# Superposition: norms and the sum over the four modes on GpSimd, weighted amplitudes written in place

## The chip, the cores and the metric

The kernel runs on one core of a Trainium2 chip, as one program. The metric is the device time of one execution in microseconds (us), as a median of several runs. Times inside the profile are counted from the start of its span. The engines are named as the profile names them: PE is TensorE, PEld its weight loads, DVE is VectorE, ACT is ScalarE, POOL is GpSimd, SP is SyncE.

## The reference, cut to what matters

A recommendation tower: 1024 samples, each with four "modes" of 512 complex amplitudes. Two encoders make the real and imaginary parts, an attention over the four modes mixes them, a complex matrix per mode gives `R` and `I`, and then the four modes are superposed. This last step is what is changed:

```python
phase = jnp.arctan2(Ii * Rj - Ri * Ij, Ri * Rj + Ii * Ij)
f = jnp.cos(phase) * strength[..., None]
sup_r = jnp.einsum('bijd,bjd->bd', f, R)
sup_i = jnp.einsum('bijd,bjd->bd', f, I)
norm = jnp.sqrt(jnp.sum(sup_r ** 2 + sup_i ** 2, axis=-1, keepdims=True) + 1e-08)
...
mr = sup_r @ meas_Mr.T - sup_i @ meas_Mi.T
mi = sup_r @ meas_Mi.T + sup_i @ meas_Mr.T
amp = jnp.sqrt(mr ** 2 + mi ** 2)
out = jax.nn.gelu(_ln(amp @ post_W.T + post_b, post_g, post_be), approximate=False)
```

The kernel takes no arctangent: the cosine of the angle between two modes follows from the squared length of the sum of the two amplitudes, each brought to length 1.

## The kernel before

Everything is float32; each matrix product is made as three products of high and low parts (`high_low_products`, lines 22 to 24). The program has three blocks with a barrier between them: `encoders`, `attend_and_project` and `top`. The change is in the second. There the order of the work on each engine is written out by hand, and the engines wait for each other through semaphores only.

The samples are 8 tiles of 128. A tile's amplitudes, `z`, are written to memory (`z_scratch`) by the projections and read back for the superposition in **units**: unit v is half the 512 positions of tile v // 2, so there are 16 units, numbers 0 to 15. A unit's amplitudes are 128 partitions x (4 modes x 2 parts x 256) in one of three slots of `z` (`SLOTS`). The load of unit v + 3 waits until unit v has been summed (`unit_done`). One unit runs so:

- ACT squares the amplitudes (`squares`, line 1343).
- DVE adds the two squares of each mode (`norms`, line 1836, 128x1024).
- ACT takes the reciprocal root and its square (`inverse`, lines 1347 and 1348).
- DVE refines it, makes the amplitudes of length 1 in `u`, and adds them in six pairs (`pairs`, lines 1840 to 1849).
- ACT squares the pairs (line 1352), DVE adds the two parts (`distances`, line 1856), ACT starts the weights (`open_weights`, lines 1356 and 1360), DVE completes them in eight small instructions (`close_weights`, line 1864).
- DVE multiplies the amplitudes by the weights into `u` (line 1870, 128x2048) and adds the four modes in two steps (line 1872, 128x1024; line 1875, 128x512, into `total`): `add_up`.
- When both units of a tile are summed, ACT squares `total` with a running sum (`lengths`, line 1372), PE transposes it (`sup_turn`, line 2161), and ACT and DVE copy the result out of PSUM as high and low parts (`columns`, line 1382; `columns_low`, line 1883). From these PE makes the measurement products (`measure`).

A unit is cut into four **pieces** on ACT and on DVE (`piece(i)`, unit i // 4, part i % 4), and the units overlap: on DVE the pieces of unit v are `pairs(v + 1)`, then `norms(v + 2)` and `close_weights(v)`, then `add_up(v)`, then `distances(v + 1)`.

The pieces are spread over three stretches of the program. The first 22, up to the middle of unit 5, stand beside the output projection of the attention for the second half of the samples (`attn`, `turn`; DVE's part there is `turn_low`, line 1781, which takes one input from PSUM). The next 10 stand beside the products with the modes' matrices (`plane_products`; DVE's part is `low`, `sum_a`, `real`, `imag`). Units 8 to 15 come after these, beside the measurement of the tiles already done (`out_sums`, line 1917, and `amplitudes_low`, line 1922, one input from PSUM). Then the block ends and `top` begins.

POOL has work earlier in the same block (sums of the attention's weighted values, lines 1642 and 1646; sums and differences of matrices, lines 1678 and 1681), and none after 2165 us.

Of the kernel before, what the change touches and what calls it, by code (L numbers as in the profile page):

```python
# [8 lines left out]
ALU = mybir.AluOpType  # L9
# [3 lines left out]
P = 128  # L13
# [670 lines left out]
def attend_and_project(nc, s_scr, w_qkv, b_qk, w_out, wo_high, wo_low, rows, spare, b_v, b_o, w_int, identity, o_scr, a_scr,  # L684
# [3 lines left out]
    MODS, HALVES = s_scr.shape[:2]  # L688
    BT = s_scr.shape[-1] // P
    HG, _, ENC, KB, COLS = w_qkv.shape  # L690
    TILES = HALVES * BT
    D = 64
    HPG = COLS // 3 // D
    QK = 2 * HPG * D
    HD = HPG * D
    PIECES = ENC * KB
    RAW = 4
    PARTS = ENC + 1
# [15 lines left out]
    HALF_U = SUPS // HALVES  # L714
    SLOTS = 3
# [31 lines left out]
    def last_of(v):  # L747
        return HALF_U * (v // HALF_U + 1)
# [9 lines left out]
    with ExitStack() as ctx:  # L758
        def over(kb, name, shape, dt, extra=0):

            with ExitStack() as here:
                if kb or extra:
                    here.enter_context(nc.sbuf_tensor(f"{name}_below", [P, kb * 256 + extra // 4], F32))
                return here.enter_context(nc.sbuf_tensor(name, shape, dt))

        def sem(name):
            return ctx.enter_context(nc.semaphore(name))
# [7 lines left out]
        v = over(92, "att_v", [P, VBUF, ENC, MODS, HD], F32)  # L775
# [32 lines left out]
        total = over(0, "pos_total", [P, ENC, N512], F32)  # L808
        cols = over(4, "pos_cols", [P, 2, ENC * KB, P], F32R)
        sq = over(12, "pos_sq", [P, MODS, ENC, HD], F32)  # L810
        norm = over(20, "pos_norm", [P, MODS, HD], F32)
        inv = over(24, "pos_inv", [P, MODS, HD], F32)
        inv_sq = over(28, "pos_inv_sq", [P, MODS, HD], F32)
        u = over(32, "pos_u", [P, MODS, ENC, HD], F32)
        z = over(40, "pos_z", [P, SLOTS, MODS, ENC, HD], F32)
        both = over(64, "pos_both", [P, NPAIR, ENC, HD], F32)
        apart = over(76, "pos_apart", [P, NPAIR, HD], F32)
        weight = over(82, "pos_weight", [P, MODS, HD], F32)
# [72 lines left out]
        projected = sem("att_projected")  # L891
# [9 lines left out]
        pair_added = sem("att_pair_added")  # L901
# [1 line left out]
        dve_summed = sem("att_dve_summed")  # L903
        o_stored = [sem(f"att_o_stored_{n}") for n in range(MODS)]
        eps_set = sem("att_eps_set")
        steps = sem("att_steps")
        vec = sem("att_vec")

        consts_set = sem("pos_consts_set")
# [24 lines left out]
        squared = sem("pos_squared")  # L934
        normed = sem("pos_normed")
        inverted = sem("pos_inverted")
        paired = sem("pos_paired")
        pair_squared = sem("pos_pair_squared")
        pair_summed = sem("pos_pair_summed")
        opened = sem("pos_opened")  # L940
        unit_done = sem("pos_unit_done")
        length_done = sem("pos_length_done")
        sup_turned = sem("pos_sup_turned")
# [22 lines left out]

        @block.sync
        def _(sp):
            def hold(semaphore, value):
                sp.wait_ge(semaphore, value)  # L970
                sp.sem_inc(steps, 1)

            for x in range(2):
                sp.dma_start(prod[x * BIASES:(x + 1) * BIASES].rearrange("p x d -> p (x d)")[:, 0:QK],
                             b_qk.rearrange("g e c -> (g e) c")).then_inc(consts_ld, 16)
# [6 lines left out]
            for i in range(2, STEPS):  # L982
                U, n = divmod(i, MODS)
                T = U % TILES
                hold(projected, (i - 1) * PARTS)
                if U == BT and n == MODS - 1:

                    for done, count in zip(last_stored, LAST_STORES):
                        sp.wait_ge(done, count)
                sp.dma_start(s_cols[:, n % 2].bitcast(F32).rearrange("p x e k b -> p (x e k) b"),  # L990
                             s_scr[n, T // BT, :, :, :, :, T % BT * P:(T % BT + 1) * P]
                             .rearrange("p x e k b -> p (x e k) b")).then_inc(s_ld[n % 2], 16)
                if n == MODS - 1 and 2 <= U < 2 + MODS:
                    sp.dma_start(ws_scr[U - 2, :, 0], w_int[U - 2, :, 0]).then_inc(ws_copied, 16)
                if n == MODS - 1 and 6 <= U < 6 + ENC:
                    sp.dma_start(wm_scr[U - 6], w_meas[:, U - 6]).then_inc(meas_copied, 16)
# [614 lines left out]
        def _(pool):  # L1611
# [59 lines left out]
            for S in range(MODS):  # L1671
# [8 lines left out]
                pool.wait_ge(ws_stored, 32 * S + 16)  # L1680
                nc.gpsimd.tensor_tensor(w_sum[:], w_both[:, 1], w_both[:, 0], ALU.subtract).then_inc(w_summed, 1)

        @block.vector
        def _(dve):
            own = [0]

            def then(ins):

                ins.then_inc(vec, 1)
                own[0] += 1  # L1690
                dve.wait_ge(vec, own[0])
# [139 lines left out]
                    nc.vector.tensor_tensor(z_rows[H][:, tau % 3, 1], z_rows[H][:, tau % 3, 1],  # L1831
                                            banks[:, tau % 3 * 2], ALU.add).then_inc(imag_out, 1)

            def norms(v):
                dve.wait_ge(squared, v + 1)
                nc.vector.tensor_tensor(norm[:], sq[:, :, 0], sq[:, :, 1], ALU.add).then_inc(normed, 1)

            def pairs(v):
                dve.wait_ge(inverted, v + 1)
                then(nc.vector.scalar_tensor_tensor(inv_sq[:], inv_sq[:], -0.5, norm[:], ALU.mult, ALU.mult))  # L1840
                then(nc.vector.scalar_tensor_tensor(inv[:], inv_sq[:], 1.5, inv[:], ALU.add, ALU.mult))
                for e in range(ENC):
                    ins = nc.vector.scalar_tensor_tensor(u[:, :, e], z[:, v % SLOTS, :, e], NUDGE, inv[:],
                                                         ALU.add, ALU.mult)
                then(ins)
                at = 0
                for i in range(MODS - 1):
                    n = MODS - 1 - i
                    ins = nc.vector.tensor_tensor(both[:, at:at + n], u[:, i + 1:MODS],
                                                  u[:, i:i + 1].to_broadcast([P, n, ENC, HD]), ALU.add)  # L1850
                    at += n
                ins.then_inc(paired, 1)

            def distances(v):
                dve.wait_ge(pair_squared, v + 1)
                nc.vector.tensor_tensor(apart[:], both[:, :, 0], both[:, :, 1], ALU.add).then_inc(pair_summed, 1)
# [10 lines left out]
                    then(ins)  # L1867

            def add_up(v):
                then(nc.vector.tensor_tensor(u[:], z[:, v % SLOTS],  # L1870
                                             weight[:].unsqueeze(2).to_broadcast([P, MODS, ENC, HD]), ALU.mult))
                then(nc.vector.tensor_tensor(u[:, 0:2], u[:, 0:2], u[:, 2:4], ALU.add))
                if v % 2 == 0 and v >= 2:
                    dve.wait_ge(sup_turned, v)
                nc.vector.tensor_tensor(total[:, :, v % 2 * HD:(v % 2 + 1) * HD], u[:, 0], u[:, 1], ALU.add
                                        ).then_inc(unit_done, 1)

            def columns_low(t):
                keep = t >= KEPT
                out = kept_cols(t) if keep else cols  # L1880
                for e in range(ENC):
                    dve.wait_ge(high_done, 2 * t + e + 1)
                    nc.vector.tensor_tensor(
                        out[:, 1, e * KB:(e + 1) * KB], sup_banks(t)[:, e].rearrange("p (k q) -> p k q", q=P),
                        out[:, 0, e * KB:(e + 1) * KB].bitcast(F32), ALU.subtract).then_inc(low_done, 1)

            def piece(i):
                v, q = divmod(i, 4)
                last = last_of(v)
                t = v // 2 - 1  # L1890
                if q == 0:
                    if v + 1 < last:
                        pairs(v + 1)
                    if v % 2 and t >= 0:
                        columns_low(t)
                elif q == 1:
                    if v + 2 < last:
                        norms(v + 2)
                    close_weights(v)
                elif q == 2:  # L1900
                    add_up(v)
                elif v + 1 < last:
                    distances(v + 1)
# [92 lines left out]
            for pair in range(HALF_P):  # L1996
                if pair + 1 < HALF_P:
                    sum_a(pair + 1)
                    low(pair + 1, 0)
                else:  # L2000
                    turn_low(HALF_H)
                real(pair)
                if pair + 1 < HALF_P:
                    low(pair + 1, 1)
                else:
                    norms(0)
                imag(pair)
                if pair + 1 < HALF_P:
                    low(pair + 1, 2)
            dve.wait_ge(a_low_done, PLANES * HALF_P)  # L2010
            pairs(0)
            norms(1)
            turn_low(HALF_H + 1)
            for slot in range(3):
                dve.wait_ge(z_stored[slot], stores_until(2 * HALF_P - 1, slot))
# [13 lines left out]
            for pair in range(HALF_P, PAIRS):  # L2029
                if pair + 1 < PAIRS:  # L2030
                    sum_a(pair + 1)
                for i in shares(1, pair - HALF_P):
                    piece(i)
                if pair + 1 < PAIRS:
                    low(pair + 1, 0)
                real(pair)
                if pair + 1 < PAIRS:
                    low(pair + 1, 1)
                else:
                    norms(HALF_U)  # L2040
                imag(pair)
                if pair + 1 < PAIRS:
                    low(pair + 1, 2)
            pairs(HALF_U)
            norms(HALF_U + 1)
            distances(HALF_U)
            for i in range(4 * HALF_U, 4 * SUPS):
                piece(i)
# [536 lines left out]
```

## Time and profile before

| | |
|---|---|
| median of 3 runs | 2765.0 us (2764.95 to 2765.42) |
| the profiled execution | 2761.8 us, its span 2759.7 us |
| PE busy | 2558.1 us, 93% |
| DVE busy | 2152.6 us, 78% |
| ACT busy | 1398.8 us, 51% |
| POOL busy | 513.7 us, 19% |

The shares are means over very different stretches. The units of the superposition lie between 2186 us and 2653 us; the rows below are read from stretches of that part.

### The profile page before, as it was taken

To read this page: it belongs to the slowest core of one execution; us is meant where nothing else is said; L and a number is where in the kernel's file an instruction comes from. 1 tells how busy PE (TensorE), PEld (TensorE's weight loads), DVE (VectorE), ACT (ScalarE), POOL (GpSimd) and SP (SyncE) were. 2 spreads that over 40 slices of the span, in tenths; PEclk is the share of its full clock that TensorE was granted. 3 is DMA by queue.
4 is the path that set the end of the run, shared out by engine and by line. 5 is a ranking of instruction groups with operands and counts; after the bars stand their busy time and mean duration, and the time that the engine had idled before them with its cause. 6 is when DMAs were issued, how large, how long until landed. Compare 5 with 4: busy or idle time off the path is not lost. (4 is left out here: it accounts for less than half of the span.)

```text
span 2759.7 us, 31972 instructions
## 1 busy us (share of the span) xinstructions
PE 2558.1 (93%) x12456; PEld 2156.7 (78%) x12456; DVE 2152.6 (78%) x2114; ACT 1398.8 (51%) x2298; POOL 513.7 (19%) x260
## 2 busy tenths in 40 slices
PE   8999999999999999999799999999799967993568
PEld 6888888888888888888688888888678856873566
DVE  6786775778787785778468989999967799979955
ACT  3322446334323346434227777777864477546641
POOL 6000000000000000000116776777632100000000
PEclk9999999999999999999899999999899988996789
DMA  8676653466967553566646664555557636653200
GB/s 300 221 260 231 228 204 108 184 228 245 361 247 273 204 223 108 193 227 243 217 122 180 180 193 144 153 153 157 176 211 267 231 131 221 229 205 129 84 35 0
DMA packets 293833, 531.66 MB, mean 193 GB/s; under 512 B 15450, under 2 KB 191770, under 8 KB 284723
## 3 DMA queue, kind: packets, MB, share of 16 engines
q1 hardware_dynamic: 248754, 450.25, 47.2%
q10 hardware_dynamic: 43712, 79.18, 8.1%
q8 instruction: 98, 1.61, 0.2%
q0 software_dynamic: 1216, 0.20, 0.1%
q14 instruction: 53, 0.43, 0.1%
HBM read 431.00 MB, written 104.86 MB: 194 GB/s over the span
## 5 line engine op out<-in xcount | busy, mean ns | idle before, releaser
L336 ACT CAST enc_w_high<-enc_raw 128x1024 fp32r<-128x1024 f32 x238 | 249.9, 1050 | 742.3 <-PE enc_banks L24 706.4
L485 DVE TENSOR_TENSOR enc_w_low<-enc_raw,enc_w_high 128x1024 fp32r<-128x1024 f32 x238 | 291.0, 1223 | 279.7 <-ACT enc_w_high L336 279.2
L22 PE MATMUL enc_banks<-enc_a_high,enc_w_high 128*128 128x512 f32 x1008 | 393.1, 390 | 0.0
L24 PE MATMUL enc_banks<-enc_a_high,enc_w_low 128*128 128x512 f32 x1008 | 392.3, 389 | 0.0
L23 PE MATMUL enc_banks<-enc_a_low,enc_w_high 128*128 128x512 f32 x1008 | 392.1, 389 | 0.0
L22 PE MATMUL enc_banks<-enc_w_high,enc_a_high 128*128 128x512 f32 x896 | 350.5, 391 | 14.8 <-DVE enc_w_low L485 11.9
L24 PE MATMUL enc_banks<-enc_w_high,enc_a_low 128*128 128x512 f32 x896 | 349.6, 390 | 0.0
L23 PE MATMUL enc_banks<-enc_w_low,enc_a_high 128*128 128x512 f32 x896 | 349.5, 390 | 0.0
L1239 ACT ACTIVATE att_pv<-att_v,att_wts 128x128 f32<-128x128 f32 x976 | 292.7, 398 | 0.6 <-POOL att_wv_low L1617 0.6
L1617 POOL TENSOR_TENSOR att_wv_low<-att_w_raw,att_wv_high 128x256 fp32r<-128x256 f32 x16 | 17.2, 1092 | 1300.8 <-ACT att_wv_high L1185 1300.7
L1718 DVE TENSOR_TENSOR att_prod<-att_qk 128x3072 f32<-128x3072 f32 x64 | 235.9, 3685 | 2.9 <-POOL att_qk L1632 1.4
L480 DVE TENSOR_TENSOR enc_raw<-enc_raw 128x1024 f32<-128x1024 f32 x170 | 206.9, 1217 | 23.8 <-DMA enc_raw<-w_enc 21.4
L22 PE MATMUL att_banks<-w_high,rows 128*128 128x512 f32 x512 | 203.6, 398 | 22.0 <-DVE w_low L1696 22.0
L22 PEld LDWEIGHTS enc_banks<-enc_a_high,enc_w_high 128*128 128x128 f32 x1008 | 189.3, 188 | 39.2 <-issue 0.2
L24 PEld LDWEIGHTS enc_banks<-enc_a_high,enc_w_low 128*128 128x128 f32 x1008 | 189.2, 188 | 39.2
L23 PEld LDWEIGHTS enc_banks<-enc_a_low,enc_w_high 128*128 128x128 f32 x1008 | 189.3, 188 | 39.0
L1726 DVE TENSOR_REDUCE att_dots<-att_prod 128x48 f32<-128x3072 f32 x64 | 214.6, 3353 | 2.2
L22 PEld LDWEIGHTS enc_banks<-enc_w_high,enc_a_high 128*128 128x128 f32 x896 | 168.9, 188 | 50.7 <-issue 15.6
L23 PE MATMUL att_banks<-w_low,rows 128*128 128x512 f32 x512 | 202.1, 395 | 0.0
L24 PE MATMUL att_banks<-w_high,rows 128*128 128x512 f32 x512 | 201.1, 393 | 0.0
L24 PEld LDWEIGHTS enc_banks<-enc_w_high,enc_a_low 128*128 128x128 f32 x896 | 168.8, 188 | 35.3
L23 PEld LDWEIGHTS enc_banks<-enc_w_low,enc_a_high 128*128 128x128 f32 x896 | 168.9, 188 | 34.6
(276 smaller groups left out, 5594.2 us busy)
## 6 DMA issues: line engine op xcount, KB each, us to landing
enc_raw<-w_enc SPq DMA_DIRECT2D x384, 512.0 KB, 4.1
rows<-s_scratch SPq DMA_DIRECT2D x64, 1024.0 KB, 5.8
enc_block_z<-x_st SPq DMA_DIRECT2D x63, 512.0 KB, 5.9
enc_block_x<-x_st SPq DMA_DIRECT2D x33, 512.0 KB, 5.7
s_scratch<-enc_h_rows ACTq DMA_DIRECT2D x16, 1024.0 KB, 4.2
o_scratch<-att_pv ACTq DMA_DIRECT2D x64, 256.0 KB, 4.0
rows<-o_scratch SPq DMA_DIRECT2D x16, 1024.0 KB, 5.4
pos_z<-z_scratch SPq DMA_DIRECT2D x16, 1024.0 KB, 6.1
```

The costliest lines, as they stand in the source:

```text
L22: pe.matmul(out, w_high, x_high, start=first, stop=False)
L23: pe.matmul(out, w_high, x_low, start=False, stop=False)
L24: return pe.matmul(out, w_low, x_high, start=False, stop=last)
L336: nc.scalar.copy(w_high[:, s % RING], raw[:, s % RING, 0]).then_inc(w_high_done, 1)
L480: nc.vector.tensor_tensor(raw[:, s % RING, 0], raw[:, s % RING, 0], raw[:, s % RING, 1], ALU.add if sign > 0 else ALU.subtract).then_inc(w ...
L485: nc.vector.tensor_tensor(w_low[:, s % RING], raw[:, s % RING, 0], w_high[:, s % RING].bitcast(F32), ALU.subtract).then_inc(w_low_done, 1)
L1239: ins = nc.scalar.mul(pv[:, n, :, here], v[:, v_slot(U)].rearrange("p e m f -> p e (m f)")[:, :, here], wts[:, n, x:x + 1])
L1617: nc.gpsimd.tensor_tensor(wv_low[:, i // KB, i % KB], w_raw[:, i % RAW, QK:COLS], wv_high[:, i // KB, i % KB].bitcast(F32), ALU.subtract). ...
L1718: ins = nc.vector.tensor_tensor(prod[:].rearrange("p (m x) d -> p m (x d)", m=MODS), keys, query.unsqueeze(1).to_broadcast([P, MODS, HPG * ...
L1726: then(nc.vector.tensor_reduce(dots[:, n * MODS * HPG:(n + 1) * MODS * HPG].rearrange("p x c -> p (x c)"), prod[:], AX_X, ALU.add))
```

## The change

Three of DVE's instructions per unit go to POOL, and the buffer `u` is no longer used for the weighted amplitudes:

- `norms(v)` is made by POOL, for each of the 16 units.
- DVE's multiplication writes over the loaded amplitudes in `z` and signals `weighted`. DVE no longer waits for its own result there.
- POOL makes the two additions over the modes, in place in `z`, and signals `unit_done`.
- In POOL's stream `norms(v + 2)` stands ahead of the sum of unit v.
- A semaphore `steps`, which SP raised and nobody waited for, is gone.

```diff
+            def total_up(v):
+                here = z[:, v % SLOTS]
+                pool.wait_ge(weighted, v + 1)
+                nc.gpsimd.tensor_tensor(here[:, 0:2], here[:, 0:2], here[:, 2:4], ALU.add).then_inc(pair_added, 1)
+                pairs[0] += 1
+                pool.wait_ge(pair_added, pairs[0])
+                if v % 2 == 0 and v >= 2:
+                    pool.wait_ge(sup_turned, v)
+                nc.gpsimd.tensor_tensor(total[:, :, v % 2 * HD:(v % 2 + 1) * HD], here[:, 0], here[:, 1], ALU.add
+                                        ).then_inc(unit_done, 1)
+
+            def norms(v):
+                pool.wait_ge(squared, v + 1)
+                if v:
+                    pool.wait_ge(paired, v)
+                nc.gpsimd.tensor_tensor(norm[:], sq[:, :, 0], sq[:, :, 1], ALU.add).then_inc(normed, 1)
+
+            for start in (0, HALF_U):
+                norms(start)
+                norms(start + 1)
+                for v in range(start, start + HALF_U):
+                    if v + 2 < start + HALF_U:
+                        norms(v + 2)
+                    total_up(v)
...
             def add_up(v):
-                then(nc.vector.tensor_tensor(u[:], z[:, v % SLOTS],
-                                             weight[:].unsqueeze(2).to_broadcast([P, MODS, ENC, HD]), ALU.mult))
-                then(nc.vector.tensor_tensor(u[:, 0:2], u[:, 0:2], u[:, 2:4], ALU.add))
-                if v % 2 == 0 and v >= 2:
-                    dve.wait_ge(sup_turned, v)
-                nc.vector.tensor_tensor(total[:, :, v % 2 * HD:(v % 2 + 1) * HD], u[:, 0], u[:, 1], ALU.add
-                                        ).then_inc(unit_done, 1)
+                nc.vector.tensor_tensor(z[:, v % SLOTS], z[:, v % SLOTS],
+                                        weight[:].unsqueeze(2).to_broadcast([P, MODS, ENC, HD]), ALU.mult
+                                        ).then_inc(weighted, 1)
...
                 elif q == 1:
-                    if v + 2 < last:
-                        norms(v + 2)
                     close_weights(v)
```

DVE's stream in the last stretch, around unit 12, before the change. `pos_norm` is the sum of the squares, `pos_weight` the weights, `pos_u` the working buffer, `pos_apart` the distances; the shape is that of the output.

```order
L1849 TENSOR_TENSOR pos_both<-pos_u 128x512
L1917 TENSOR_TENSOR att_banks<-mea_sq 128x256 [waits mea_squares_done]
L1836 TENSOR_TENSOR pos_norm<-pos_sq 128x1024 [waits pos_squared]
L1864 SCALAR_TENSOR_TENSOR pos_weight<-pos_apart,att_small,pos_weight 128x256 [waits pos_opened]
L1864 SCALAR_TENSOR_TENSOR pos_weight<-pos_apart,att_small,pos_weight 128x256 [waits att_vec]
L1870 TENSOR_TENSOR pos_u<-pos_z,pos_weight 128x2048 [waits att_vec]
L1872 TENSOR_TENSOR pos_u<-pos_u 128x1024 [waits att_vec]
L1875 TENSOR_TENSOR pos_total<-pos_u 128x2x256 [waits pos_sup_turned,att_vec]
L1917 TENSOR_TENSOR att_banks<-mea_sq 128x256 [waits mea_squares_done]
L1856 TENSOR_TENSOR pos_apart<-pos_both 128x1536 [waits pos_pair_squared]
L1840 SCALAR_TENSOR_TENSOR pos_inv_sq<-pos_inv_sq,pos_norm 128x1024 [waits pos_inverted]
```

The same place after the change (line numbers there are 11 to 17 higher):

```order
L1866 TENSOR_TENSOR pos_both<-pos_u 128x512
L1928 TENSOR_TENSOR att_banks<-mea_sq 128x256 [waits mea_squares_done]
L1881 SCALAR_TENSOR_TENSOR pos_weight<-pos_apart,att_small,pos_weight 128x256 [waits pos_opened]
L1881 SCALAR_TENSOR_TENSOR pos_weight<-pos_apart,att_small,pos_weight 128x256 [waits att_vec]
L1887 TENSOR_TENSOR pos_z<-pos_z,pos_weight 128x2048 [waits att_vec]
L1928 TENSOR_TENSOR att_banks<-mea_sq 128x256 [waits mea_squares_done]
L1873 TENSOR_TENSOR pos_apart<-pos_both 128x1536 [waits pos_pair_squared]
L1857 SCALAR_TENSOR_TENSOR pos_inv_sq<-pos_inv_sq,pos_norm 128x1024 [waits pos_inverted]
```

The norm and the two additions have left DVE's stream; what followed them follows the pairs and the multiplication directly. On POOL, which had nothing here, the stream of the last stretch now repeats these rows for each unit:

```order
L1694 TENSOR_TENSOR pos_norm<-pos_sq 128x1024 [waits pos_paired,pos_squared]
L1682 TENSOR_TENSOR pos_z<-pos_z 128x1024 [waits pos_weighted]
L1687 TENSOR_TENSOR pos_total<-pos_z 128x2x256 [waits pos_sup_turned,att_pair_added]
L1694 TENSOR_TENSOR pos_norm<-pos_sq 128x1024 [waits pos_paired,pos_squared]
L1682 TENSOR_TENSOR pos_z<-pos_z 128x1024 [waits pos_weighted]
L1687 TENSOR_TENSOR pos_total<-pos_z 128x2x256 [waits att_pair_added]
```

The norm of unit v + 2 waits for the pairs of unit v + 1 (`paired`), the first addition for the multiplication of unit v (`weighted`), the second for the first.

## Rows read from the trace of the kernel before

**Rows 1.** Stretches: length, busy time of PE, PEld, DVE, ACT, POOL; clock, DMA.
```profile
2218.00:2334.00 116.00, 94.61 (x434) 77.48 (x435) 113.39 (x131) 84.49 (x104) 0.00 (x0) 0.89 0.53 181
2334.00:2470.00 136.00, 128.78 (x561) 105.52 (x561) 117.02 (x117) 74.80 (x74) 0.00 (x0) 0.97 0.61 215
2514.00:2653.00 139.00, 78.78 (x601) 78.17 (x602) 134.71 (x157) 91.14 (x95) 0.00 (x0) 0.77 0.29 96
```

**Rows 2.** Waits, 2197 to 2334 us: total, times, longest.
```profile
PE att_banks L22 <- DVE pos_late_o_low L1781: 10.6, 3, 5.4
```

**Rows 3.** Timeline of DVE in unit 12: start, duration, line, operation.
```profile
2589.61 1.22 DVE L1836 TENSOR_TENSOR pos_norm<-pos_sq 128x1024 f32<-128x1024 f32 x1
2590.74 3.37 DVE L1864 SCALAR_TENSOR_TENSOR pos_weight<-pos_apart,att_small,pos_weight 128x256 f32<-128x256 f32 x8
2594.15 2.29 DVE L1870 TENSOR_TENSOR pos_u<-pos_z,pos_weight 128x2048 f32<-128x2048 f32 x1
...
2598.34 0.42 DVE L1917 TENSOR_TENSOR att_banks<-mea_sq 128x256 f32<-128x256 f32 x1
2598.68 1.75 DVE L1856 TENSOR_TENSOR pos_apart<-pos_both 128x1536 f32<-128x1536 f32 x1
```

**Rows 4.** Single lines over the whole run: ns min/median/max, first and last start.
```profile
L1642 POOL TENSOR_TENSOR att_pv<-att_pv x61: 2350/2408/3919, 1455.1 to 2023.2; 128x1024 f32<-128x1024 f32 x61
L1646 POOL TENSOR_TENSOR att_pv<-att_pv x61: 1265/1333/4422, 1458.0 to 2025.6; 128x512 f32<-128x512 f32 x61
L1718 DVE TENSOR_TENSOR att_prod<-att_qk x64: 3345/3359/4816, 1396.7 to 1995.7; 128x3072 f32<-128x3072 f32 x64
```

**Rows 5.** Timeline of POOL from 1536 us.
```profile
1536.11 2.40 POOL L1642 TENSOR_TENSOR att_pv<-att_pv 128x1024 f32<-128x1024 f32 x1
1538.58 4.30 POOL L1646 TENSOR_TENSOR att_pv<-att_pv 128x512 f32<-128x512 f32 x1
```

**Rows 6.** Timeline of DVE at the same place.
```profile
1537.72 4.00 DVE L1718 TENSOR_TENSOR att_prod<-att_qk 128x3072 f32<-128x3072 f32 x1
```

**Rows 7.** Timeline of POOL from 2023 us.
```profile
2023.16 2.41 POOL L1642 TENSOR_TENSOR att_pv<-att_pv 128x1024 f32<-128x1024 f32 x1 [9.10 <-ACT att_pv L1239]
2025.65 2.15 POOL L1646 TENSOR_TENSOR att_pv<-att_pv 128x512 f32<-128x512 f32 x1
2027.76 5.57 POOL L1678 TENSOR_TENSOR pos_w_sum<-pos_w_raw 128x2048 f32<-128x2048 f32 x1
```

**Rows 8.** Timeline of DVE at the same place.
```profile
2022.43 2.72 DVE L1781 SCALAR_TENSOR_TENSOR pos_o_low<-att_banks,att_small,pos_o_high 128x512 fp32r<-128x512 f32 x4
2025.06 3.82 DVE L1767 TENSOR_TENSOR att_pv<-att_v,att_wts 128x1024 f32<-128x1024 f32 x2
2028.92 5.50 DVE L1772 TENSOR_TENSOR att_pv<-att_pv 128x1024 f32<-128x1024 f32 x1
```

**Rows 9.** DVE's busy time in two stretches, L1781, then L1883.
```profile
2218.00:2334.00 116.00, 16.33 (x24) 0.89 0.53 181
...
2514.00:2653.00 139.00, 5.12 (x8) 0.77 0.29 96
```

**Rows 10.** The same for L1922.
```profile
2514.00:2653.00 139.00, 3.64 (x3) 0.77 0.29 96
```

**Rows 11.** Timeline of DVE in unit 15, the last sum.
```profile
2649.56 1.22 DVE L1872 TENSOR_TENSOR pos_u<-pos_u 128x1024 f32<-128x1024 f32 x1
```

**Rows 12.** Timeline of ACT, what waits for it (in brackets: idle time before).
```profile
2651.54 1.03 ACT L1372 ACTIVATE att_banks<-pos_total 128x1024 f32<-128x1024 f32 x1 [4.39 <-DVE pos_total L1875]
```

**Rows 13.** Timeline of ACT at unit 9, the start of the last stretch.
```profile
2489.10 1.15 ACT L1347 ACTIVATE pos_inv<-pos_norm,att_small 128x1024 f32<-128x1024 f32 x1 [9.64 <-DVE pos_norm L1836]
```

**Rows 14.** DMA issues: KB each, median us from issue to landing.
```profile
pos_z<-z_scratch SPq DMA_DIRECT2D x16, 1024.0 KB, 6.1
```

**Rows 15.** Timeline of ACT from 2604 us.
```profile
2604.70 1.91 ACT L1343 ACTIVATE pos_sq<-pos_z 128x2048 f32<-128x2048 f32 x1 [0.27 <-DMA pos_z<-z_scratch]
...
2614.03 1.06 ACT L1348 ACTIVATE pos_inv_sq<-pos_inv 128x1024 f32<-128x1024 f32 x1
```

**Rows 16.** Timeline of DVE, where the result of the row before is taken up.
```profile
2621.73 1.22 DVE L1840 SCALAR_TENSOR_TENSOR pos_inv_sq<-pos_inv_sq,pos_norm 128x1024 f32<-128x1024 f32 x1
```

More of the change, by code:

```diff
@@ L905, in attend_and_project @@
         eps_set = sem("att_eps_set")
-        steps = sem("att_steps")
         vec = sem("att_vec")
@@ L940, in attend_and_project @@
         opened = sem("pos_opened")
+        weighted = sem("pos_weighted")
         unit_done = sem("pos_unit_done")
@@ L968, in _ @@
         def _(sp):
-            def hold(semaphore, value):
-                sp.wait_ge(semaphore, value)
-                sp.sem_inc(steps, 1)
             for x in range(2):
@@ L984, in _ @@
                 T = U % TILES
-                hold(projected, (i - 1) * PARTS)
+                sp.wait_ge(projected, (i - 1) * PARTS)
                 if U == BT and n == MODS - 1:
@@ L1832, in imag @@
                                             banks[:, tau % 3 * 2], ALU.add).then_inc(imag_out, 1)
-            def norms(v):
-                dve.wait_ge(squared, v + 1)
-                nc.vector.tensor_tensor(norm[:], sq[:, :, 0], sq[:, :, 1], ALU.add).then_inc(normed, 1)
             def pairs(v):
@@ L2004, in _ @@
                     low(pair + 1, 1)
-                else:
-                    norms(0)
                 imag(pair)
@@ L2011, in _ @@
             pairs(0)
-            norms(1)
             turn_low(HALF_H + 1)
@@ L2038, in _ @@
                     low(pair + 1, 1)
-                else:
-                    norms(HALF_U)
                 imag(pair)
@@ L2044, in _ @@
             pairs(HALF_U)
-            norms(HALF_U + 1)
             distances(HALF_U)
```

## The prediction, made before the changed kernel ran

> **What bounds the kernel now.** I took the busy time in stretches first, because PE's 93% over the whole span says nothing about the part that is changed. [Rows 1] give the three stretches that hold the units. Beside the attention's output projection (units 0 to 4, 116 us) DVE is busy 113.4 us and PE only 94.6: DVE sets the pace, and PE does wait for it [rows 2]. Beside the products with the modes' matrices (units 5 to 7, 136 us) PE is busy 128.8 and DVE 117.0: PE sets the pace and DVE has 19 us to spare. In the last stretch (units 8 to 15, 139 us) DVE is busy 134.7 and PE 78.8: DVE alone sets the end. POOL has no instruction in any of them. So the change takes work from the engine that bounds two of the three stretches and gives it to an idle one. The second view is the timeline of one unit on DVE, for what the removed instructions cost; the third is POOL's and DVE's timelines where both work at once, which before the change is only in the attention.
>
> **What is removed.** In [rows 3] the norm starts at 2589.61 and the next instruction at 2590.74: 1.13 us. From the start of the multiplication to the next foreign instruction are 2598.34 - 2594.15 = 4.19 us; alone it takes 2.29 less an overlap of 0.08 with its successor, 2.21. The two additions are worth 1.98. DVE saves 3.11 us per unit.
>
> **What is added.** POOL needs 2.40 us for 128x1024 and 1.33 for 128x512 [rows 4], against DVE's 1.22 for 128x1024 [rows 3]. That alone would cost little on an idle engine. But the two engines shut each other out. In [rows 5, 6] the DVE multiplication asks at 1537.72 while POOL works until 1538.51; it takes 4.00 instead of 3.36 and ends at 1541.72, which is 3.21 after POOL's end. POOL's next addition asks at 1538.58, takes 4.30 instead of 1.33, and ends 1.16 after DVE. [Rows 7, 8] show it in a chain: POOL's 128x2048 sum ends at 2033.33; DVE's addition, asked for at 2028.92, takes 5.50 instead of 1.22 and ends at 2034.42, 1.09 after. So an instruction that finds the other engine at work waits for its whole rest, and of its own time only 0.13 to 0.17 us (the start) lies under that wait. Whoever asked first goes first, so they alternate. What isn't stopped is also there: the four instructions of line 1781, with one input from PSUM, take 2.72 us together under POOL's 2.41 us addition, neither longer than alone.
>
> One hold of POOL therefore takes 2.40 - 0.13 = 2.27 us from DVE (norm, first addition) or 1.33 - 0.13 = 1.20 (second), if DVE wants an instruction with two SBUF inputs just then: 5.74 per unit, against 3.11 saved. Nearly all that is left on DVE in a unit is of that kind (lines 1840 to 1870). It is not stopped where an instruction with a PSUM input stands right behind POOL's request, or where DVE would be idle.
>
> **The last stretch.** Saved are the additions of units 8 to 14 (7 x 1.98 = 13.9; unit 15 comes below) and the norms of units 10 to 15 (6 x 1.13 = 6.8): 20.7 us. Held, at most: 7 x 3.47 = 24.3 and 6 x 2.27 = 13.6, together 37.9. Cover by order: POOL asks for a norm when the pairs are done. Behind the pairs stand the two copies of line 1883 in units 9, 11 and 13 (1.2 us each, from [rows 9], 5.12 for eight), line 1922 in unit 13 (1.2, [rows 10], of which what is left of the 2.27 counts), line 1917 in units 10 to 12 (0.34 each, from the two starts in [rows 3]): 5.7 us. Behind the multiplication stand line 1922 in unit 11 and line 1917 in units 10, 11, 12 and 14: 2.6. That is 8.3. DVE's idle time is 4.3 us; where it falls on a hold can't be known, I take half, 2.1. Held: 37.9 - 8.3 - 2.1 = 27.5. **Net +6.8 us.**
>
> **The attention stretch.** Saved 5 x 3.11 = 15.6. Held at most 5 x 5.74 = 28.7. Here `turn_low`, 16.3 us of line 1781 [rows 9], is the cover, but only where it stands behind a request: after the pieces 4 and 16 (a norm each, 2.27) and 10 (the additions, 2.6), and line 1883 in piece 12 (1.2): 8.3. Idle 2.6 us, between none and all of it used: net +2.2 to +4.8. **I take +3**, nearer the lower end, as DVE is not PE's only wait here. The stretch behind it absorbs its own share: three units at no more than 2.6 each are 8 us in 19 us of DVE's slack.
>
> **The two ends.** Where the last stretch begins, ACT waits 9.64 us for the norm of unit 9 [rows 13]; it will be 2.40 instead of 1.22 on that chain: **+1.2**. At its end ACT's `lengths` waits 4.39 us for the last sum [rows 12]. From 2649.56 [rows 11] to 2651.54 are 1.98 us; on POOL 2.40 + 0.08 + 1.33 = 3.81: **+1.8**. Both are on the path, as PE, ACT and DVE wait for nothing else there.
>
> The weighted amplitudes written in place cost nothing by themselves. The slot is freed later: the sum ends 1.8 us later, and up to 1.7 more if DVE's line 1856 gets in first. The load takes 6.1 us [rows 14], and ACT's squares already waited 0.27 for it once [rows 15], so they start some 3 us later. The result is wanted late, though: the inverse of unit 14 ends at 2615.09 [rows 15] and DVE takes it up at 2621.73 [rows 16], 6.6 us later. Those 3 us and the norm's own 1.2 fit. SP's removed counting hides behind its waits.
>
> **Sum:** 3 + 6.8 + 1.2 + 1.8 = +12.8, say 13 us. The profiled execution would go from 2761.8 to 2774.8; the median of the runs lies 3.2 above that execution, so 2765 + 13 = 2778 us.
>
> **The rule that decides, and its rows.** No row shows an instruction of the form SCALAR_TENSOR_TENSOR with two SBUF inputs beside POOL; the stopped ones of [rows 6, 8] are all TENSOR_TENSOR. Two thirds of DVE's work in a unit (lines 1840, 1841, 1843, 1864) has the first form. I treat both alike, since the row that differs (line 1781) has a PSUM input.
> The Trainium skill, page "SBUF — State Buffer", section "Who interferes with whom", says that DVE and GpSimd share one port pair under an exclusive lock and that any DVE instruction with two SBUF inputs contends with a GpSimd instruction that reads SBUF. By that rule the form makes no difference, and the sum stays at +13.
>
> **Rivals.** *Only TENSOR_TENSOR is stopped.* Then in a unit only line 1856 is held, by the first addition. Last stretch: 7 x 2.27 - 2.6 = 13.3 against 20.7 saved, -7.4; attention: 4 x 2.27 = 9.1 against 15.6, -6.5; with the ends' +3, about -11: 2754 us. Chance 0.12. *The holds are hidden* (POOL asks only when DVE is idle or reads PSUM): at best -20.7 - 15.6 + 3 = -33, 2732 us; against it is that DVE is idle only 4.3 and 2.6 us. Chance 0.03. *It evens out*, within 5 us of before: all 13 us of PSUM-input work and all idle time cover holds; for it, that the order of the requests may shift. Chance 0.07. *The holds find no cover*, because POOL's requests drift away from those few instructions, or the later slot makes the squares late by more than the 6.6 us: 37.9 - 20.7 = 17.2, 28.7 - 15.6 = 13.1, and the ends' 3: +33, 2798 us. It decides from the point where a load takes more than about 8 us instead of 6.1. Chance 0.10. The forecast itself has 0.68; its own range is 2768 to 2793.
>
> **Numbers.** A measurement of this kernel can tell about 0.2%, 5.5 us, from no change. Faster takes the first two rivals, 0.15; the same 0.07; slower 0.78. The range of 8 in 10 leaves out those two and a part of the last: 2766 to 2795.
>
> **What the changed profile would show.** POOL: 48 more instructions, those of 128x1024 at 2.4 us or more. DVE: line 1856 (now 1873) at 1.75 + 2.0 where it follows the multiplication, line 1840 (now 1857) at 1.22 + 1.1, the first of line 1864 (now 1881) longer after the pairs. DVE in the last stretch still busy above 95%, in a stretch of some 146 to 150 us instead of 139. If line 1857 stays at 1.22 while POOL works, the first rival holds. If DVE's idle time grows and ACT waits for loads of `z`, it is the slot. The most likely error is in the cover: whether a request meets DVE at an instruction that isn't stopped.

## The result, and the profile after

| | before | after |
|---|---|---|
| median (six runs each) | 2765.25 us | 2779.08 us |
| lowest and highest | 2764.95 to 2765.83 | 2777.47 to 2781.32 |
| profiled execution, its span | 2761.8, 2759.7 us | 2779.2, 2777.4 us |
| DVE busy | 2152.6 us | 2155.2 us |
| POOL busy, instructions | 513.7 us, 260 | 639.2 us, 308 |

The changed kernel is slower, by half a percent: ratio 1.005, 95% interval 1.0038 to 1.0063, in time +13.8 us (10.5 to 17.4). The forecast was 2778 us, or +13. DVE gave 48 instructions away and is busy 2.6 us longer than before.

The page's first part after the change, busy time, share of the span and instructions by engine:

```profile
PE 2560.8 (92%) x12456; PEld 2159.3 (78%) x12456; DVE 2155.2 (78%) x2066; ACT 1398.7 (50%) x2298; POOL 639.2 (23%) x308
```

The three stretches that answer to [rows 1] (length, busy time of PE, PEld, DVE, ACT, POOL; clock, DMA share, GB/s):

```profile
2222.00:2339.00 117.00, 96.83 (x436) 79.27 (x436) 112.35 (x118) 85.39 (x104) 38.15 (x15) 0.88 0.50 174
2339.00:2474.00 135.00, 127.71 (x555) 104.62 (x555) 115.57 (x108) 74.07 (x74) 22.33 (x7) 0.97 0.62 222
2521.00:2668.00 147.00, 77.93 (x600) 77.31 (x600) 140.46 (x136) 89.36 (x93) 52.44 (x21) 0.76 0.27 90
```

The last one has grown from 139 to 147 us, and DVE is busy in 140.5 of them (96%) with 21 instructions fewer. The middle one has not grown. In the first, PE's wait of [rows 2] went from 10.6 to 12.4 us.

What happens in a unit is seen in unit 9, where nothing covers a hold. DVE's timeline after the change (start, duration, line, operation):

```profile
2541.32 2.29 DVE L1887 TENSOR_TENSOR pos_z<-pos_z,pos_weight 128x2048 f32<-128x2048 f32 x1
2543.53 1.75 DVE L1873 TENSOR_TENSOR pos_apart<-pos_both 128x1536 f32<-128x1536 f32 x1
2545.20 3.42 DVE L1857 SCALAR_TENSOR_TENSOR pos_inv_sq<-pos_inv_sq,pos_norm 128x1024 f32<-128x1024 f32 x1
2548.66 2.20 DVE L1858 SCALAR_TENSOR_TENSOR pos_inv<-pos_inv_sq,pos_inv 128x1024 f32<-128x1024 f32 x1
...
2557.04 5.52 DVE L1881 SCALAR_TENSOR_TENSOR pos_weight<-pos_apart,att_small,pos_weight 128x256 f32<-128x256 f32 x8
```

And POOL's at the same place:

```profile
2543.69 3.84 POOL L1682 TENSOR_TENSOR pos_z<-pos_z 128x1024 f32<-128x1024 f32 x1 [5.58 <-DVE pos_z L1887]
2547.62 2.16 POOL L1687 TENSOR_TENSOR pos_total<-pos_z 128x512 f32<-128x512 f32 x1
...
2557.89 2.67 POOL L1694 TENSOR_TENSOR pos_norm<-pos_sq 128x1024 f32<-128x1024 f32 x1 [8.11 <-ACT pos_sq L1339]
```

Read the two together. POOL asks at 2543.69, while line 1873 works until 2545.28; POOL's addition then ends at 2547.53, 2.25 us later. DVE's line 1857 asked at 2545.20; it ends at 2548.62, 1.09 after POOL. POOL's second addition ends 1.16 after that (2549.78), and line 1858 1.08 after that (2550.86). The four go strictly in turn. Lines 1857 and 1858 lost 2.20 and 0.97 us, the eight small instructions of line 1881 lost 2.15 (5.52 against 3.37 in [rows 3]) under the norm.

**The first rival falls here.** Line 1857 has the form SCALAR_TENSOR_TENSOR with two inputs in SBUF, and it is stopped as TENSOR_TENSOR is. The Trainium skill's rule of "SBUF — State Buffer", section "Who interferes with whom", speaks of any DVE instruction with two SBUF inputs; this trace agrees (1.22 us alone, 3.42 beside POOL).

**Where the last stretch's time went.** A stretch that can be cut at the same two events in both kernels is the one from the start of unit 8's multiplication to the start of unit 15's. Before, whole and then DVE's busy time in lines 1840, 1841, 1856, 1864 and 1917:

```profile
2510.99:2647.24 136.25, 78.53 (x600) 77.91 (x600) 132.35 (x156) 92.97 (x97) 0.00 (x0) 0.78 0.29 97
...
2510.99:2647.24 136.25, 7.31 (x6) 0.78 0.29 97
2510.99:2647.24 136.25, 7.35 (x6) 0.78 0.29 97
2510.99:2647.24 136.25, 12.25 (x7) 0.78 0.29 97
2510.99:2647.24 136.25, 23.37 (x56) 0.78 0.29 97
2510.99:2647.24 136.25, 5.12 (x12) 0.78 0.29 97
```

After, whole and then the same five, now lines 1857, 1858, 1873, 1881 and 1928:

```profile
2517.91:2661.97 144.06, 77.93 (x600) 77.31 (x600) 140.12 (x136) 92.45 (x96) 49.59 (x19) 0.76 0.28 92
...
2517.91:2661.97 144.06, 13.84 (x6) 0.76 0.28 92
2517.91:2661.97 144.06, 8.33 (x6) 0.76 0.28 92
2517.91:2661.97 144.06, 22.01 (x7) 0.76 0.28 92
2517.91:2661.97 144.06, 28.89 (x56) 0.76 0.28 92
2517.91:2661.97 144.06, 9.08 (x12) 0.76 0.28 92
```

The same instructions take 6.5, 1.0, 9.8, 5.5 and 4.0 us more: 26.8 us of holds. The other lines of DVE that stayed are unchanged. Against that stand the 5 norms and 14 additions that left, 19.5 us. The stretch grew by 7.8; DVE's idle time in it is 3.9 us in both kernels, so none of it took up a hold. The 0.5 us that is missing lies in the starts between neighbours.

**The cover, where there is one.** "Cover" is an instruction with a PSUM input, or idle time, that stands behind POOL's request, so that nothing is held. In unit 13 POOL's norm asks while DVE has three instructions with a PSUM input (two of line 1896, shown as one row, and line 1933):

```profile
2622.95 1.28 DVE L1896 TENSOR_TENSOR pos_late_cols<-att_banks,pos_late_cols 128x512 fp32r<-128x512 f32 x2
2624.15 1.22 DVE L1933 TENSOR_TENSOR mea_amp<-att_banks,mea_amp 128x1024 fp32r<-128x1024 f32 x1
2625.28 3.46 DVE L1881 SCALAR_TENSOR_TENSOR pos_weight<-pos_apart,att_small,pos_weight 128x256 f32<-128x256 f32 x8
```

```profile
2623.19 2.38 POOL L1694 TENSOR_TENSOR pos_norm<-pos_sq 128x1024 f32<-128x1024 f32 x1 [8.41 <-DVE pos_both L1866]
```

POOL works from 2623.19 to 2625.57; the first instruction that it could stop asks at 2625.28, and the eight take 3.46 instead of 3.37: all but 0.09 us is covered.

**The end.** The last multiplication starts at 2661.97, and ACT's `lengths`, which waits for the sum of both additions, at:

```profile
2668.05 1.03 ACT L1368 ACTIVATE att_banks<-pos_total 128x1024 f32<-128x1024 f32 x1 [6.17 <-POOL pos_total L1687]
```

That is 6.08 us; before it was 2651.54 - 2647.24 = 4.30.

### The profile page after: what moved, and what is told of

It is laid out like the page before. It is cut to its first block and busy times, and to the rows that moved or that the text cites. A ratio compares the mean times of both kernels' runs of the same rounds, so it can differ in the third digit from the quotient of the medians.

```text
span 2777.4 us, 31925 instructions
## 1 busy us (share of the span) xinstructions
PE 2560.8 (92%) x12456; PEld 2159.3 (78%) x12456; DVE 2155.2 (78%) x2066; ACT 1398.7 (50%) x2298; POOL 639.2 (23%) x308
## 3 DMA queue, kind: packets, MB, share of 16 engines
q8 instruction: 98, 1.61, 0.2%
## 5 line engine op out<-in xcount | busy, mean ns | idle before, releaser
L22 PEld LDWEIGHTS enc_banks<-enc_w_high,enc_a_high 128*128 128x128 f32 x896 | 169.0, 189 | 51.0 <-issue 16.3
```

The source lines that it names most:

```text
L22: pe.matmul(out, w_high, x_high, start=first, stop=False)
```

## The experiments

A chip's runs drift apart by a few us before the units even begin (in the profiles, unit 0's first square starts at 2186.0 before and 2187.4 after). So beside the medians I give the distance of events from that square, as a difference to the profile of before: a program's end so counted is +16.3 for the changed kernel, where the medians say +13.8. The unchanged kernel's own median was 2765.25 us beside the changed one and 2762.9 to 2763.3 in the rounds of the experiments, in which the changed kernel did not run again; so its +13.8 and the experiments' differences of medians compare only to about 2 us. Before, the events lie at 128.9 (multiplication of unit 4), 308.0 (distances of unit 8), 325.0 (multiplication of unit 8), 461.2 (of unit 15), 465.5 (last sum taken up) and 573.7 us (end).

| us, against before | unit 4 | distances 8 | unit 8 | unit 15 | last sum | end |
|---|---|---|---|---|---|---|
| changed kernel | 3.7 | 4.8 | 5.5 | 13.4 | 15.1 | 16.3 |
| norms on POOL | 3.1 | 4.5 | 5.2 | 6.4 | 6.4 | 6.7 |
| sums on POOL | 0.3 | 0.3 | 0.3 | 7.8 | 9.5 | 9.9 |
| POOL only writes | -9.4 | -4.1 | -4.2 | -20.7 | -19.5 | -18.4 |
| POOL does next to nothing | -10.8 | -9.4 | -9.4 | -26.2 | -27.9 | -26.1 |
| in place, all on DVE | -0.4 | -0.5 | -0.5 | -0.4 | -0.5 | -0.5 |
| units 8 to 15 only | -0.2 | 1.2 | 2.0 | 9.9 | 11.6 | 13.3 |
| units 0 to 7 only | 5.4 | 5.0 | 5.0 | 5.0 | 5.0 | 4.9 |
| norms twice | 16.9 | 21.7 | 24.5 | 42.8 | 44.6 | 46.8 |
| six places with cover | -1.5 | -1.2 | -1.2 | -1.9 | -1.9 | -1.0 |
| six places without | 3.8 | 6.7 | 6.7 | 8.9 | 8.9 | 9.2 |

Each experiment starts from the changed kernel, with two functions that say for each unit which engine makes the norm and the sum. What is not on POOL is made by DVE at its old place, the sum in place in `z`.

**1. Norms only.**

```diff
+    def norm_on_pool(v):
+        return True
+    def sum_on_pool(v):
+        return False
...
+                then(nc.vector.tensor_tensor(here[:, 0:2], here[:, 0:2], here[:, 2:4], ALU.add))
+                nc.vector.tensor_tensor(total[:, :, v % 2 * HD:(v % 2 + 1) * HD], here[:, 0], here[:, 1], ALU.add
+                                        ).then_inc(unit_done, 1)
```

> Only the 16 norms are made by POOL; the weighting (in place) and both additions stay on DVE. Exclusion theory (a POOL instruction takes its whole hold from a DVE instruction with two SBUF inputs): last stretch 6 x 2.27 = 13.6 held, less 5.7 of cover, against 6.8 saved, +1.1; the start of the stretch +1.2; attention about +1 to +2. Sum +3 to +5 us against the kernel before. Latency theory (POOL is only slower and its results are late, DVE isn't held): -6.8 in the last stretch, -5.6 in the attention, +1.2 at the start, so -8 to -11 us.

Measured: 2769.91 against 2763.31 us, ratio 1.0024 (1.0014 to 1.0034), +6.6; +6.7 from unit 0 on. That is slightly above the 3 to 5 us of exclusion, and on the other side of zero from the -8 to -11 of latency. The norms alone lose, mostly in the attention stretch (+3.1) and at the start of the last one (+1.4).

**2. Sums only.**

```diff
+    def norm_on_pool(v):
+        return False
+    def sum_on_pool(v):
+        return True
```

> Only the two additions over the modes are made by POOL, in place; the norms stay on DVE. Exclusion theory: last stretch 24.3 held less 2.6 of cover against 13.9 saved, +7.8; end +1.8; attention about +2: +8 to +12 us. Latency theory: -13.9, -9.9 in the attention as far as PE lets it, +1.8: -15 to -22 us.

Measured: 2776.52 against 2763.31, ratio 1.0049 (1.0032 to 1.0066), +13.2; +9.9 from unit 0 on. By the medians that is just above the 8 to 12 us of exclusion, by the profile within them, and latency's -15 to -22 is far off. Nearly all of it comes in the last stretch (+7.5) and its end (+1.7); in the attention stretch the sums come out even. The two parts add up to 16.6 from unit 0 on, the whole is 16.3. In the medians they add up to 19.8 against 13.8, with intervals of 3 to 5 us to either side.

**3. POOL only writes.** The norms and the sums over the modes are left out: POOL fills their outputs by two memsets each, in the same places with the same signals. It is still at work for 1.96 us and 1.11 us, but reads nothing.

```diff
-                nc.gpsimd.tensor_tensor(norm[:], sq[:, :, 0], sq[:, :, 1], ALU.add).then_inc(normed, 1)
+                again(lambda x: nc.gpsimd.memset(x, 1.0), norm[:]).then_inc(normed, 1)
```

> As the changed kernel, with the same waits and signals, but POOL's three instructions per unit are each replaced by two memsets of the same output, one after the other. They read nothing; the norms and the sum over the modes are left out. POOL should stay occupied for a similar time. Exclusion theory, if it is POOL's reading that meets DVE's second input: DVE's instructions keep their undisturbed times (line 1857 of the changed kernel 1.22 us, line 1873 1.75 us) and the time falls to 20 to 28 us below the kernel before. If writing excludes DVE too, or if the latency of POOL's steps is what costs: the time stays within 5 us of the changed kernel, +9 to +17.

Measured: 2741.43 against 2763.31, ratio 0.9916 (0.9899 to 0.9932), -21.9. POOL's timeline in unit 11:

```profile
2582.66 1.96 POOL L1698 MEMSET pos_z<- 128x1024 f32 x2 [3.68 <-DVE pos_z L1911]
2584.67 1.11 POOL L1703 MEMSET pos_total<- 128x512 f32 x2
```

DVE's at the same time:

```profile
2582.85 1.75 DVE L1896 TENSOR_TENSOR pos_apart<-pos_both 128x1536 f32<-128x1536 f32 x1
2584.52 1.22 DVE L1880 SCALAR_TENSOR_TENSOR pos_inv_sq<-pos_inv_sq,pos_norm 128x1024 f32<-128x1024 f32 x1
```

Two instructions of the kind that was stopped above run at their own 1.75 and 1.22 us while POOL is busy. Over the whole run these two lines (ns min/median/max, first and last start) were never stopped:

```profile
L1896 DVE TENSOR_TENSOR pos_apart<-pos_both x16: 1749/1751/1759, 2212.0 to 2617.7; 128x1536 f32<-128x1536 f32 x16
L1880 DVE SCALAR_TENSOR_TENSOR pos_inv_sq<-pos_inv_sq,pos_norm x16: 1211/1218/1227, 2196.5 to 2602.8; 128x1024 f32<-128x1024 f32 x16
```

This is the experiment that separates the causes: it is not that POOL is at work, nor that it writes SBUF, nor that DVE and POOL exchange signals. What is left is POOL's reading while DVE wants two SBUF inputs. A memset differs from an addition in its arithmetic too, and no run here separates the two. The rule of the Trainium skill cited above goes by the reading: such a DVE instruction contends "with a GpSimd instruction that reads SBUF, not with one that only writes it"; the trace agrees, by -21.9 us where the reading kernel has +13.8.

**4. POOL does next to nothing.** As before, with memsets of one column. The norms and the sums over the modes are left out again. This is what giving the work away would be worth if POOL cost nothing.

```diff
-                nc.gpsimd.tensor_tensor(norm[:], sq[:, :, 0], sq[:, :, 1], ALU.add).then_inc(normed, 1)
+                nc.gpsimd.memset(norm[:] if v == 0 else norm[:, 0, 0:1], 1.0).then_inc(normed, 1)
```

> As the changed kernel, but POOL's three instructions per unit write a single element per partition (full size for the first of each only, so that the buffers are filled): the norms and the sum over the modes are left out, the signals stay. It gives the most that taking the three instructions off DVE could bring. Both theories: 25 to 33 us below the kernel before. If it is much less, DVE's instructions were not what set the end.

Measured: 2734.19 against 2763.31, ratio 0.9891 (0.9874 to 0.9907), -29.1. So POOL's holds and its slower pace together cost 29.1 + 13.8 = 43 us (26.1 + 16.3 = 42 from unit 0 on) and the removal earned 29.

Experiment 3 gave 7 to 8 us less, though its memsets stopped nothing. The last stretch is as short in both (-16.6 and -16.8 us from the multiplication of unit 8 to that of unit 15). 5.3 us of the difference are there by the distances of unit 8, for which no cause is shown; 2.9 come between the last multiplication and the last sum, where POOL's two memsets are on the path.

**5. In place, all on DVE.**

```diff
+    def norm_on_pool(v):
+        return False
+    def sum_on_pool(v):
+        return False
```

> Nothing is given to POOL: DVE makes the norms and both additions as before, only the weighted amplitudes are written over the loaded ones and SP's unused counting is gone. Both theories: the same as the kernel before, within 0.2%. A difference would mean that writing in place, not POOL, carries a part of the result.

Measured: 2765.06 against 2762.91, ratio 1.0007 (0.9998 to 1.0017), +2.2; -0.5 from unit 0 on. Writing over the loaded amplitudes costs nothing that can be measured.

**6. Units 8 to 15 only**, and **7. units 0 to 7 only.**

```diff
+    def norm_on_pool(v):
+        return v >= HALF_U
+    def sum_on_pool(v):
+        return v >= HALF_U
```

The seventh has `v < HALF_U` in both.

> The whole change, but for units 8 to 15 only; units 0 to 7 stay on DVE. By my sum +9.8 us against the kernel before (6.8 in the last stretch, 1.2 and 1.8 at its ends); by the trace after, where the stretch was worth 8 to 9, up to +12. If the delay of the first units had been what costs: near 0.

> The whole change, but for units 0 to 7 only. By my sum +3 us, by the trace after, in which the products with the modes' matrices end 4 to 5 us later, +4 to +5. Exclusion theory: the same or slightly slower, never faster. Latency theory: faster, by up to 15 us, as DVE sets the pace in the attention stretch.

Measured: 2777.12 and 2769.63 against 2762.91, ratios 1.0052 (1.0035 to 1.0068) and 1.002 (1.001 to 1.003), +14.2 and +6.7. Both medians came out above what was expected (9.8 to 12, and 3 to 5); from unit 0 on they are +13.3 and +4.9, so the sixth stays above and the seventh does not. The sixth shows +1.2 up to the distances of unit 8, 0.8 to the multiplication, 7.9 over the stretch, 1.7 at its end, and then 1.7 more after the last sum, which no expectation had. The seventh has its +5 complete by unit 4; the stretch with the modes' matrices adds nothing, as PE paces it. The two parts add up to 18.2 from unit 0 on, where the whole is 16.3, and to 20.9 in the medians.

**8. Norms twice.** POOL makes each norm two times.

```diff
-                nc.gpsimd.tensor_tensor(norm[:], sq[:, :, 0], sq[:, :, 1], ALU.add).then_inc(normed, 1)
+                again(lambda x: nc.gpsimd.tensor_tensor(norm[:], sq[:, :, 0], sq[:, :, 1], ALU.add), 0).then_inc(normed, 1)
```

> The changed kernel, but POOL makes each norm twice, one after the other with a wait between. Exclusion theory: each second norm holds DVE for up to 2.27 us more, and where the first had cover from instructions with a PSUM input the second has none: 13 units in DVE-bound stretches, so 25 to 32 us on top of the changed kernel, +39 to +46 against the kernel before. Latency theory: a norm's result is wanted some 5 us after it is there, so 2.4 us more are hidden but for the start of the last stretch: 2 to 4 us on top of the changed kernel.

Measured: 2810.01 against 2762.91, ratio 1.017 (1.0153 to 1.0187), +47.1, which is 33 more than the changed kernel's +13.8: some 2.1 us for each of the 16 further norms, the size of one hold, though nothing at all was added to DVE. From unit 0 on it is 46.8 - 16.3 = 30.5 more. Exclusion was expected to add 25 to 32, latency 2 to 4: the profiles lie within the first, the medians just above it.

**9. Six places with cover**, and **10. six without.** The same number of norms and sums is on POOL, three each, in units where instructions with a PSUM input stand behind the request, or where none do.

```diff
+    def norm_on_pool(v):
+        return v in (3, 13, 15)
+    def sum_on_pool(v):
+        return v in (1, 2, 11)
```

The tenth has norms 1, 2 and 9 and sums 0, 3 and 9.

> POOL makes the norms of units 3, 13 and 15 and the additions of units 1, 2 and 11, all others stay on DVE (the weighting is in place throughout). These are the six places where an instruction with a PSUM input stands right behind POOL's request on DVE. Exclusion theory: most of each hold is covered, so 3 x 1.13 + 3 x 1.98 = 9.3 saved against about half of that held: -3 to -6 us, the first version faster than the kernel before. If the cost came with POOL's latency or the later slots, it would be at best even; if cover doesn't work, +4.

> The same amount of work moved, three norms and three sums, but at places where DVE goes on with an instruction that reads SBUF twice, or where the chain waits for the result: the norms of units 1, 2 and 9, the additions of units 0, 3 and 9. Exclusion theory: 3 x 2.27 + 3 x 3.47 = 17.2 held less some idle time, against 9.3 saved: +5 to +8 us. Latency theory: no difference between these six places and the other six but for units 1 and 9, so within 2.5 us of that kernel.

Measured: 2760.62 and 2770.43 against 2763.26, ratios 0.9991 (0.9982 to 1.0) and 1.0023 (1.0013 to 1.0033): -2.6 and +7.2. With cover the norms take their own time on POOL, over the whole run (ns min/median/max, first and last start):

```profile
L1704 POOL TENSOR_TENSOR pos_norm<-pos_sq x3: 2356/2364/2375, 2240.3 to 2608.2; 128x1024 f32<-128x1024 f32 x3
```

Place is worth 9.8 us between two kernels that do the same work on the same engines. It is not cover alone: in the tenth the chain also waits for the norms of units 1 and 9, for which the expectation allowed up to 2.5 us. The ninth is the fastest version with all its work in it, but its gain, a little under the 3 to 6 us that I expected, is at the edge of what can be told from no change, and from unit 0 on it is only 1.0.

**The holds counted.** Take every DVE instruction from 2185 us on whose duration is over 0.15 us above the shortest of its tiles and shape in all twelve profiles, and add up what is over. The sums are 49.4 us in the changed kernel (31 instructions), 18.7 with the norms alone, 31.9 with the sums alone, 78.1 with the norms twice, 4.9 and 11.5 in the ninth and the tenth, and none in experiments 3, 4 and 5 or in the kernel before. Holds appear where POOL's additions do, and nowhere else.

## Why the prediction was right, and where it missed

- **Mechanism.** Right: the two engines take turns whenever DVE wants two SBUF inputs and POOL reads (unit 9 above; experiment 3 beside experiment 4). The rivals "holds hidden" (-33) and "evens out" fall with the measured +13.8, "no cover" (+33) with the norm of unit 13.
- **Form.** I had no row for SCALAR_TENSOR_TENSOR and treated it as TENSOR_TENSOR. Right, seen in lines 1857, 1858 and 1881.
- **Attention stretch.** Predicted +3, measured +3.7 up to unit 4's multiplication and +3.4 up to unit 7's. That lies within the 2.2 to 4.8 that the count allowed; the +3 itself was a choice in it. The split was not predicted: norms +3.1, sums 0.3. Counted alone, the first half gives +5.4 instead of 3.7 up to unit 4, so this term is known to about 2 us.
- **Start of the last stretch.** Predicted +1.2, measured 1.2 to 1.4 up to the distances of unit 8.
- **Last stretch.** Predicted +6.8, measured 7.8, and 0.7 for the norm of unit 10, which I had counted in it: 8.5 us. Three parts of this term were mis-sized and partly cancelled. For the 19 requests of units 8 to 14 from the first multiplication on I had 35.6 us at most, less 8.3 cover and 2.1 idle, 25.2; measured are 26.8.
  - *A hold is 0.1 us smaller than I took it:* 2.15 to 2.21 and 0.97 to 1.10 where nothing covers, against 2.27 and 1.20. Over the 19 norms and additions that is about 2.3 us less.
  - *Half of DVE's idle time as cover, 2.1 us:* wrong. Idle stayed at 3.9 us; 2.2 of it is one wait, for the weights of unit 15, when POOL has nothing to do.
  - *Line 1917 as cover, 2.4 us in seven places:* wrong, and the error that I could have avoided by reading the code. It writes to PSUM but takes both inputs from SBUF, so it isn't cover, it is held itself. After the change its instructions (line 1928) are stopped three times:

```profile
2579.98 1.68 DVE L1928 TENSOR_TENSOR att_banks<-mea_sq 128x256 f32<-128x256 f32 x1
...
2588.51 1.53 DVE L1928 TENSOR_TENSOR att_banks<-mea_sq 128x256 f32<-128x256 f32 x1
...
2633.25 2.04 DVE L1928 TENSOR_TENSOR att_banks<-spare 128x256 f32<-128x256 f32 x1 [0.51 <-ACT spare L1428]
```

  Each is 0.43 us alone. The cover by lines 1883 and 1922 came about nearly as counted: 35.6 - 2.3 - 26.8 leaves 6.5 us, of which 1.1 is the second addition of unit 14, under two copies of line 1896 that I had not counted. That leaves 5.4, against the 5.9 of the 8.3 that were theirs.
- **End.** Predicted +1.8, measured +1.8 (6.08 against 4.30 us).
- **In place, and the later slot.** Predicted nothing; experiment 5 confirms the first. The squares did become late, as the wait shows (in us: total, times, longest; 2474 to 2670 us after the change):

```profile
ACT pos_sq L1339 <- DMA pos_z<-z_scratch: 16.0, 5, 3.6
```

  Before, it was 0.6 us. DVE never waited for it, as foreseen: its only two waits in the last stretch are the 2.21 us for unit 15's weights and 0.51 us for a square of the measurement.
- **Not predicted:** +1.2 us after the last sum. From the start of `lengths` PE is at half its clock (1.2 GHz) for 9.1 us instead of 7.7, before:

```profile
2651.60:2659.30 7.70, 5.06 (x23) 4.69 (x24) 4.56 (x4) 6.23 (x7) 0.00 (x0) 0.51 0.83 306
```

  and after:

```profile
2668.10:2677.30 9.20, 6.55 (x30) 6.18 (x31) 5.01 (x4) 6.82 (x7) 0.00 (x0) 0.51 0.66 256
```

  Experiment 4 has +1.8 there, and 10.0 us at half clock from its `lengths` (2624.64) on:

```profile
2624.70:2634.60 9.90, 7.26 (x33) 6.90 (x34) 6.45 (x5) 6.80 (x7) 0.00 (x0) 0.50 0.64 238
```

  The two go together in all twelve profiles: 7.5 us and -0.2 in the seventh, 7.7 and +0.0 in the fifth, 8.1 and +0.3 in experiments 1 and 2, 8.7 and +0.8 in the ninth, 9.1 and +1.2 here, 9.8 and +1.7 in the sixth, 10.5 and +2.2 with the norms twice. So each us more at half clock goes with some 0.8 us more to the end. The clock had fallen while PE stood idle, waiting for `lengths` (16.4 us before, 18.5 after); what decides when it rises again stays open. The whole is smaller than the intervals of the medians.

The sum came out as 13 against 13.8 in the medians and 16.3 in the profile. What it lacks of the profile's figure is 1.7 us in the last stretch, 1.2 after it, 0.4 in the attention and rounding. That the sum lies within 1 us of the medians is in part luck: the medians are uncertain by 3.5 us, errors of both signs meet in the last stretch, and the loss at the end was not foreseen.

## What to carry to other kernels

Before giving an instruction to GpSimd, ask what VectorE does at that moment: if it wants two SBUF inputs, as it did here, each GpSimd instruction that reads SBUF costs it nearly that instruction's whole duration (2.2 us for 128x1024), twice what the same work takes on VectorE itself (1.13 to 1.22 us). In this kernel it came out even or slightly better (experiment 9, -2.6 us) only where VectorE instructions with an input from PSUM stood behind the request. GpSimd instructions that only write held nothing up (experiment 3). For each neighbour look at where its inputs are, not where its output goes, and count idle time as cover only where it falls on the request.

## What the runs showed of the hardware

- POOL's memsets, busy for 1.96 us, did not stop DVE's two-input instructions at all (at most 1.76 and 1.23 us in 16 of each, as alone).
- An instruction of 0.43 us that writes to PSUM was stopped for up to 1.61 us because of its two SBUF inputs.
- When both engines have work in line, they take turns: four instructions in a row in unit 9 ended 2.25, 1.09, 1.16 and 1.08 us after the one before, and POOL's 128x1024 additions over the modes took from 2.34 to 5.00 us.
- After the last sum, each us more at half clock (granted clock 0.5) went with some 0.8 us more to the end of the program, in twelve profiles (7.5 to 10.5 us at half clock, -0.2 to +2.2 us).
